# Query remainders in the normalised input's SBUF buffer instead of the shared PSUM bank

**Trace summary.** The page is one execution under the profiler, slowest core; times in us unless marked ns, Lnnn a source line. Parts: engine busy times, 40 slices in busy tenths (PEclk is TensorE's granted clock), DMA queues, the critical chain, the costliest instruction groups (busy, mean ns, idle before and its releaser), DMA issues. The chain is left out here.

```text
span 1379.9 us, 19626 instructions
## 1 busy us (share of the span) xinstructions
PE 1241.7 (90%) x5302; PEld 493.5 (36%) x5394; DVE 1233.4 (89%) x3965; ACT 1066.0 (77%) x1445; POOL 1221.8 (89%) x259
## 2 busy tenths in 40 slices
PE   3666899999999999999999999999999999998897
PEld 1111234333333434333343433333343333334343
DVE  4988999999999999999999999999999999999420
ACT  2354677979797887979798797979879797879852
POOL 2699989999999999999999999999999999999910
PEclk9876899999999999999999999999999999999999
DMA  3564445444543555454545544544454444444100
GB/s 105 148 187 112 129 113 151 120 130 126 132 137 118 133 136 138 105 145 120 133 116 143 131 126 123 135 128 131 119 154 119 120 130 124 138 121 106 54 5 11
DMA packets 89470, 167.37 MB, mean 121 GB/s; under 512 B 18192, under 2 KB 54160, under 8 KB 89360
## 3 DMA queue, kind: packets, MB, share of 16 engines
q1 hardware_dynamic: 89252, 165.82, 44.4%
q10 hardware_dynamic: 108, 0.30, 0.1%
HBM read 150.59 MB, written 15.47 MB: 120 GB/s over the span
## 5 line engine op out<-in xcount | busy, mean ns | idle before, releaser
L987 POOL TENSOR_TENSOR logits<-max_row,logits 128x4096 f32<-128x4096 f32 x128 | 1139.2, 8916 | 69.3 <-DMA max_row<-max_scratch 67.0
L810 DVE CUSTOM_DVE_ANT_0 logits<-s_bank,coeff 128x512 f32<-128x512 f32 x1024 | 690.2, 675 | 0.0
L1039 ACT ACTIVATE logits<-logits 128x1024 f32<-128x1024 f32 x512 | 507.8, 1047 | 52.1 <-POOL logits L987 50.9
L760 DVE TENSOR_SCALAR coeff<-brow,bcol 128x516 bf16<-128x516 bf16 x1024 | 482.1, 471 | 50.3 <-PE s_bank L552 36.7
L552 PE MATMUL s_bank<-mov_stack,stat_stack 128*128 128x512 bf16 x932 | 330.1, 394 | 49.9 <-DVE rowmax L810 41.6
L572 PE MATMUL aux_bank<-logits,v_pad 128*32 128x512 f32 x2048 | 268.7, 622 | 26.2 <-ACT logits L1039 16.2
L703 PE MATMUL f_bank<-hid_b,h_sb 128*128 128x512 f32 x512 | 250.7, 597 | 0.8 <-ACT hid_b L1154 0.6
L692 PE MATMUL f_bank<-hid_a,h_sb 128*128 128x512 f32 x512 | 243.8, 592 | 0.1
L552 PEld LDWEIGHTS s_bank<-mov_stack,stat_stack 128*128 128x128 bf16 x1024 | 98.0, 98 | 383.5 <-issue 195.4
L692 PEld LDWEIGHTS f_bank<-hid_a,h_sb 128*128 128x128 f32 x512 | 95.0, 190 | 86.5 <-issue 78.0
L703 PEld LDWEIGHTS f_bank<-hid_b,h_sb 128*128 128x128 f32 x512 | 93.8, 190 | 77.4 <-issue 66.5
(11 more groups left out here) (101 smaller groups left out, 912.6 us busy)
## 6 DMA issues: line engine op xcount, KB each, us to landing
max_row<-max_scratch SPq DMA_DIRECT2D x128, 512.0 KB, 4.2
brow<-bucket_scratch SPq DMA_DIRECT2D x63, 522.0 KB, 6.4
mov_stack<-q_scratch SPq DMA_DIRECT2D x192, 96.0 KB
stat_stack<-q_scratch SPq DMA_DIRECT2D x189, 96.0 KB
max_scratch<-rowmax_T SPq DMA_DIRECT2D x512, 1.0 KB
q_scratch<-q_parts SPq DMA_DIRECT2D x16, 384.0 KB, 4.7
x_in<-in_x SPq DMA_DIRECT2D x16, 256.0 KB, 3.1
q_scratch<-q_parts SPq DMA_DIRECT2D x16, 256.0 KB, 5.1
```

The costliest lines, as they stand in the source:

```text
L760: nc.vector.tensor_scalar(coeff[:, k % 3, :].rearrange("p (r n) -> p r n", r=ROW_RUNS), brow[:, h // 4 % 2, h % 4, :, 0:RUN], bcol[:, b % ...
L810: nc.vector.tensor_tensor_reduce(out=logits[:, ring(b, k), :], in0=tile_bank(k)[:], in1=coeff[:, k % 3, 0:SEQ], scale=float(E) ** -0.5, sc ...
L987: nc.gpsimd.tensor_tensor(tiles, max_row[:, m % 2].unsqueeze(2).broadcast_to([P, GROUP, ST, SEQ]), tiles, ALU.subtract).then_inc(below_max ...
L1039: nc.scalar.activation(logits[:, first:first + 2, :], logits[:, first:first + 2, :], ACT.Exp, scale=-1.0).then_inc(probs_done, 1)
```

**Old kernel.**

| | us |
|---|---|
| median of three runs | 1386.21 (1383.75 to 1386.71) |
| the profiled execution | 1381.73 |
| its span | 1379.9 |
| TensorE matmul busy | 1241.7 (90%) |
| VectorE busy | 1233.4 (89%) |
| GpSimd busy | 1221.8 (89%) |
| ScalarE busy | 1066.0 (77%) |

**Computes.**

```python
def attention(x, Wq, bq, Wv, bv, hyperplanes):        # H = 16 heads of 8, NB = 64, NH = 6
    q = (x @ Wq.T + bq).reshape(B, S, H, Dh)
    v = (x @ Wv.T + bv).reshape(B, S, H, Dh)
    qa = concatenate([q, ones((B, S, H, 1))], axis=-1)
    bits = (einsum('bshe,en->bshn', qa, hyperplanes) >= 0)
    b_hs = einsum('bshn,n->bsh', bits, 2 ** arange(NH)).transpose(0, 2, 1)
    scores = einsum('bhsd,bhtd->bhst', q, q) / sqrt(E)
    same = (b_hs[:, :, :, None] == b_hs[:, :, None, :])
    attn = softmax(scores * (NB - 2 + same), axis=-1)
    return einsum('bhst,bhtd->bhsd', attn, v)          # heads merged again

def ffn(x):                                            # 128 -> 512 -> 512 -> 512 -> 128
    h = silu(x @ w1.T * s1) * (x @ w2.T * s2)
    h = gelu(h @ h1.T * t1)
    h = gelu(h @ h2.T * t2)
    return h @ w3.T * s3

x = x + layernorm(attention(layernorm(x)))
x = x + layernorm(ffn(layernorm(x)))
```

**Change tried.** The first remainder is computed from `qT`, the query with its bias that already lies in SBUF, and is written to `x_in`; the middle part and the second remainder read it there. TensorE now waits for the two readers of the bank (the copy to `qT` and the high part) before it uses the bank again, and the load of the next input waits for the four steps instead of for the transposes. The slots of nearly all steps are set anew.

```diff
-GATE_SLOTS = (44, 45, 48, 49)
-UP_SLOTS = (46, 47, 51, 52)
-FIRST_HIDDEN_SLOTS = (56, 56, 58, 61, 62, 62, 63, 64, 64, 67, 67, 72, 72, 73, 73, 75)
-SECOND_HIDDEN_SLOTS = (77, 80, 81, 83, 83, 83, 86, 88, 88, 88, 90, 91, 92, 95, 96, 98)
-SILU_SLOTS = (44, 48)
-MULTIPLY_SLOTS = (47, 48, 52, 52)
-OUTPUT_SLOTS = (100, 103, 105, 105)
-FIRST_GELU_SLOTS = (67, 71)
-SECOND_GELU_SLOTS = (87, 96)
+GATE_SLOTS = (44, 45, 49, 50)
+UP_SLOTS = (47, 48, 51, 55)
+FIRST_HIDDEN_SLOTS = (56, 57, 58, 60, 60, 64, 64, 65, 65, 66, 68, 73, 73, 74, 75, 75)
+SECOND_HIDDEN_SLOTS = (78, 79, 80, 81, 81, 82, 87, 88, 89, 90, 90, 92, 94, 94, 98, 99)
+SILU_SLOTS = (44, 51)
+MULTIPLY_SLOTS = (48, 48, 54, 56)
+OUTPUT_SLOTS = (103, 103, 104, 105)
+FIRST_GELU_SLOTS = (65, 72)
+SECOND_GELU_SLOTS = (85, 97)
...
-X_STATS_SLOT = 2
-LATE_X_STATS_SLOT = 34
-X_MOMENTS_SLOT = 22
...
+X_STATS_SLOT = 10
+LATE_X_STATS_SLOT = 40
+X_MOMENTS_SLOT = 31
...
-Q_COPY_SLOT = 56
-Q_SLOT = 61
-Q_HIGH_SLOT = 57
...
+Q_COPY_SLOT = 59
+Q_SLOT = 59
+Q_HIGH_SLOT = 59
...
-Q_REST_SLOT = 61
-PROJ_SLOT = 25
-BITS_SLOT = 25
-Q_MIDDLE_SLOT = 58
...
+Q_REST_SLOT = 60
+PROJ_SLOT = 26
+BITS_SLOT = 26
+Q_MIDDLE_SLOT = 60
...
-Q_LOW_SLOT = 63
...
+Q_LOW_SLOT = 61
...
-EXP_SLOTS = (13, 13, 14, 16)
...
+EXP_SLOTS = (13, 13, 14, 17)
...
-Q_STORE_SLOT = 31
-FIRST_XNT_SLOT = 14
-FIRST_Q_STORE_SLOT = 32
-X_LOAD_SLOT = 0
...
+Q_STORE_SLOT = 29
+FIRST_XNT_SLOT = 9
+FIRST_Q_STORE_SLOT = 31
+X_LOAD_SLOT = 3
...
-                        sp.wait_ge(xnT_psum, p + 1)
+                        sp.wait_ge(q_part_steps, 4 * (p + 1))
                         sp.dma_start(x_in[:], x_view[p + 1]).then_inc(x_loaded, 16)
...
                     elif quad == 2 and query:
-                        pe.wait_ge(q_part_steps, 4 * (b + 3))
+                        pe.wait_ge(q_done, b + 3)
+                        pe.wait_ge(q_part_steps, 4 * (b + 2) + 1)
...
-                        pe.wait_ge(q_part_steps, 4 * p)
+                        pe.wait_ge(q_done, p)
+                        pe.wait_ge(q_part_steps, 4 * (p - 1) + 1)
...
                     if begun(p):
-                        pe.wait_ge(q_part_steps, 4 * (p + 1))
+                        pe.wait_ge(q_part_steps, 4 * p + 1)
...
                 if k == Q_REST_SLOT:
                     dve.wait_ge(q_part_steps, 4 * p + 1)
                     dve.wait_ge(q_done, p + 1)
-                    if not begun(p):
-
-                        dve.wait_ge(projection_in, 16 * PROJECTION_DMAS)
-                    nc.vector.scalar_tensor_tensor(out=aux_bank[:], in0=aux_bank[:], scalar=bq_sb[:],
-                                                   in1=q_parts[:, 0, :], op0=ALU.add,
-                                                   op1=ALU.subtract).then_inc(q_part_steps, 1)
+                    nc.vector.tensor_tensor(x_in[:].rearrange("p t e -> p (t e)"), qT[:], q_parts[:, 0, :],
+                                            ALU.subtract).then_inc(q_part_steps, 1)
                 if k == Q_LOW_SLOT:
                     dve.wait_ge(q_part_steps, 4 * p + 3)
-                    nc.vector.tensor_tensor(q_parts[:, 2, :], aux_bank[:], q_parts[:, 1, :],
+                    nc.vector.tensor_tensor(q_parts[:, 2, :], x_in[:].rearrange("p t e -> p (t e)"), q_parts[:, 1, :],
                                             ALU.subtract).then_inc(q_part_steps, 1)
...
                 if k == Q_MIDDLE_SLOT:
                     act.wait_ge(q_part_steps, 4 * p + 2)
-                    nc.scalar.copy(q_parts[:, 1, :], aux_bank[:]).then_inc(q_part_steps, 1)
+                    nc.scalar.copy(q_parts[:, 1, :], x_in[:].rearrange("p t e -> p (t e)")).then_inc(q_part_steps, 1)
```

More of the change, by code:

```diff
@@ L74 @@
 OUTPUT_BANK = 2
-PV_LAGS = (36, 36, 37, 38)
+PV_LAGS = (36, 37, 37, 38)
 COPY_LAG = 36
@@ L80 @@
 DIVIDE_LAGS = (39, 40)
-X_STATS_SLOT = 2
-LATE_X_STATS_SLOT = 34
-X_MOMENTS_SLOT = 22
[L87 to L90, removed]
+X_STATS_SLOT = 10
+LATE_X_STATS_SLOT = 40
+X_MOMENTS_SLOT = 31
+LATE_X_MOMENTS_SLOT = 40
+X_PREPARE_SLOT = 36
+LATE_X_PREPARE_SLOT = 41
+X_RSTD_SLOT = 37
 LATE_X_RSTD_SLOT = 45
-X_NORM_SLOT = 49
-XNT_COPY_SLOT = 54
+X_NORM_SLOT = 50
+XNT_COPY_SLOT = 53
 XNT_SLOT = 58
-Q_COPY_SLOT = 56
-Q_SLOT = 61
-Q_HIGH_SLOT = 57
-V_SLOT = 29
+Q_COPY_SLOT = 59
+Q_SLOT = 59
+Q_HIGH_SLOT = 59
+V_SLOT = 31
 V_ADD_SLOT = 32
-Q_REST_SLOT = 61
-PROJ_SLOT = 25
-BITS_SLOT = 25
-Q_MIDDLE_SLOT = 58
+Q_REST_SLOT = 60
+PROJ_SLOT = 26
+BITS_SLOT = 26
+Q_MIDDLE_SLOT = 60
 BCOL_SLOT = 28
 BCOL_COPY_SLOT = 28
-Q_LOW_SLOT = 63
+Q_LOW_SLOT = 61
 ROW_SLOT = 37
[L109 to L118, removed]
+ROW_COPY_SLOT = 36
+ATT_STATS_SLOT = 26
+ATT_MOMENTS_SLOT = 27
+ATT_PREPARE_SLOT = 26
+ATT_RSTD_SLOT = 29
+ATT_NORM_SLOT = 32
+RESIDUAL_SLOT = 33
+Y1_STATS_SLOT = 34
+Y1_MOMENTS_SLOT = 35
 Y1_PREPARE_SLOT = 36
-Y1_RSTD_SLOT = 39
+Y1_RSTD_SLOT = 37
 Y1_NORM_SLOT = 37
@@ L125 @@
 FFN_SLOT = 39
[L126 to L132, removed]
-EXP_SLOTS = (13, 13, 14, 16)
+END_STATS_SLOT = 49
+END_MOMENTS_SLOT = 52
+END_PREPARE_SLOT = 52
+END_RSTD_SLOT = 56
+END_NORM_SLOT = 60
+Y2_SLOT = 63
+SUB_SLOT = 13
+EXP_SLOTS = (13, 13, 14, 17)
 S_BANKS = 4
@@ L139 @@
 GT = GROUP * ST
-STORE_SLOT = 1
+STORE_SLOT = 2
 LOAD_SLOT = 7
-Q_STORE_SLOT = 31
-FIRST_XNT_SLOT = 14
-FIRST_Q_STORE_SLOT = 32
-X_LOAD_SLOT = 0
-ROW_STORE_SLOT = 43
-STACK_SLOT = 7
-FFN_LOAD_SLOT = 25
+Q_STORE_SLOT = 29
+FIRST_XNT_SLOT = 9
+FIRST_Q_STORE_SLOT = 31
+X_LOAD_SLOT = 3
+ROW_STORE_SLOT = 41
+STACK_SLOT = 9
+FFN_LOAD_SLOT = 18
 FFN_LOAD_STEP = 3
-X_RES_SLOT = 46
+X_RES_SLOT = 49
 OUT_SLOT = 63
```

**Forecast.** Several nearly full engines were taken to hold the steady stretch, with VectorE priced first. From 1386 us, 4 off for the remainders, 2 added at the start and 2 off for slots gave 1382 us, range 1372 to 1393.

**Outcome.** Change in run time: +2.1%.

The changed kernel takes 1412.22 us (median; 1410.52 to 1420.69) where the kernel before takes 1386.21 us: ratio 1.0208, 95% interval 1.0188 to 1.0229. The profiled execution has a span of 1410.4 us against 1379.9.

A forecast was written before the change was run, and what follows sets the result against it.

The forecast's parts named there:

- Both steps fall to 590 ns from SBUF, 4 us in all.: VectorE's two query-remainder steps: from 759 and 685 ns to 590 ns each, 0.27 us per batch, about 4 us in 16 batches.
- Both steps are priced in SBUF by their own length alone; what GpSimd does meanwhile is put at nothing.: VectorE's two query-remainder steps: 590 ns estimated between bounds of 470 and 685 ns, with no term for GpSimd's simultaneous work.
- The moved slots give 2 us.: Moved FFN slots: may give or take a few us of waits; counted as 2 us gained, statistics coming later.
- The strongest way to the other side: FFN and layernorm slots put PE and VectorE out of step, 0.5 us per batch; 1393 us; slower overall given 0.27.
- The later load of the second input costs 2 us at the start.: At the start, the load waits for the last remainder; bits behind statistics move first scores from 28.3 by some 2 us, once.
- TensorE's earlier right to the shared bank is worth nothing.: Shared PSUM bank: TensorE may use it earlier after the change; priced at nothing.

**Why the prediction was wrong.**

The forecast was 1382 us (1372 to 1393), a little faster; the kernel took 1412.22 us against 1386.21, ratio 1.0208 (1.0188 to 1.0229).

**The main cause.** The loss has two measured parts. The larger is the moved slots: with all new slots and the old data flow, the remainders still in PSUM, the kernel took 1403.23 us (ratio 1.0127), so the slots cost some 17 us by themselves. The smaller is one VectorE operation: a remainder with both inputs in SBUF and a GpSimd subtraction, which works in SBUF for 8.9 us, don't run together; the later one waits. In the second batch of the attention, where two GpSimd subtractions follow each other without a pause, one second remainder took 8.34 us instead of 0.69; with the remainders of that one batch back in PSUM it took 0.68 us, and the kernel 1405.59 us (ratio 1.0142), so it is worth 0.66%, about 9 us, give or take 5. 17 and 9 are 26 of the 26 to 29 us that median and ratio give.

The two parts hang together. In the steady batches the new slots give GpSimd a pause of 2.9 us, in which it waits for the normalised FFN output, and nearly all remainders run in that pause. The new data flow with the old slots took 1517.81 us, 26 of its 32 remainders over 0.8 us and each ending some 0.55 us after a GpSimd operation; and with the pause taken out of the changed kernel it took 1511.91 us, with 15 such remainders. That moved slots must cost 17 us is not shown: no other set that keeps the two engines apart was tried.

The Trainium skill states the rule, in SBUF — State Buffer, section "Who interferes with whom": "A DVE instruction with two SBUF inputs contends with a GpSimd instruction that reads SBUF". The traces agree: 8.34 us against 0.69 for the same form. By the Trainium skill's same page, section "SBUF: two separate sides", the one that starts first keeps the shared ports for its whole instruction and the other waits. The traces have it both ways: a remainder waited up to 8.6 us, and a subtraction issued during a remainder took 9.32 us instead of 8.92.

**The steps of the prediction:**

- *Both steps fall to 590 ns from SBUF, 4 us in all.* This failed. They took 693 and 686 ns in the median (759 and 685 before): 0.07 us per batch, 1 us in 16 batches. The Trainium skill has this price, in VectorE: DVE Perf Modes, section "The TRN2 errata — SBUF-src ops pay a fixed extra latency per instruction": (N+151)/0.96 ns for a 32-bit addition of two tensors, 691 ns at 512 elements. The trace agrees, with 693 for a subtraction of a 16-bit from a 32-bit operand.
- *Both steps are priced in SBUF by their own length alone; what GpSimd does meanwhile is put at nothing.* This failed, and with the moved slots, below, it decides. GpSimd was 77.57 us busy in a window of 80 us, almost all of it in subtractions of 8.9 us, and in the trace before the second remainder started inside one in every steady batch but one, with 6.3 to 7.7 us of it left. In PSUM that was free:

```profile
738.55 8.95 POOL L987 TENSOR_TENSOR logits<-max_row,logits 128x4096 f32<-128x4096 f32 x1
...
740.53 0.69 DVE L859 TENSOR_TENSOR q_parts<-aux_bank,q_parts 128x512 bf16<-128x512 f32 x1
```

- *The moved slots give 2 us.* This failed in sign: 17 us the other way. In the eleven steady batches the slots alone took 80.5 us each where the kernel before takes 79.3. The strongest way to the other side did name the slots, as putting TensorE and VectorE out of step, but at 0.5 us per batch where 1.2 were lost; whether they do it in that way is not shown. (Its sum is also off: 0.5 us in 16 batches and 2 us at the start make 1396 us, not 1393.) What in the slots costs the time is not settled. With the slots alone, taking away GpSimd's pause left the time at 1402.29 us; putting the second hidden layer's matmuls back made 1413.64 us; putting the last layernorm back lengthened GpSimd's pause to 8.4 us and made 1508.95 us. Moving that layernorm alone in the kernel before made 1411.1 us.
- *The later load of the second input costs 2 us at the start.* The first scores moved from 28.3 to 31.4 us, 3.1 us. The reason given, bits that wait behind the statistics, was not enough: with the bits at 17.9 instead of 21.8 us the first scores still came at 30.9, waiting for the query's parts to be loaded, and the time did not change beyond its interval (1414.34 us). Nor is the late start most of what the first batch of the attention lost. It ended 6.1 us later than before; with the slots alone, where the first scores came at 27.9 us, it ended 4.2 us later.
- *TensorE's earlier right to the shared bank is worth nothing.* No run spoke against it or measured it by itself.

**What to carry to other kernels.**

Before an operand of VectorE is moved from PSUM to SBUF, look at what GpSimd does at that moment: with a long GpSimd operation on SBUF, a VectorE operation of two SBUF inputs waits for its end, and the profile shows the wait as a long operation of VectorE, not as idle time; minimum, median and maximum of its group show it at once, a mean hides it. One operand left in PSUM avoids it: the same step took 0.68 us inside a subtraction. Where a schedule is tuned by hand and its engines are nearly full, as VectorE, TensorE and GpSimd here at 95 to 97% of a steady stretch, a change that needs the schedule moved must be priced with the moved schedule in the old data flow: here that alone was more than half of the loss.

**What the runs showed that was not expected.**

- The second remainder, a two-tensor subtraction of 512 elements, took the same from SBUF (686 ns) as with one operand in PSUM (685 ns).
- A blocked remainder ended 0.54 to 0.56 us after the GpSimd operation in all 45 cases over 0.8 us of three kernels: 4 in the changed one, 26 with the old slots, 15 without the pause.
- The coefficient operation of VectorE (SBUF to SBUF, 16-bit, a scalar per partition as its second operand) kept 470 ns beside the same subtractions, before and after.
- In the old data flow, putting six of the new slots back, or one row, made the kernel slower than with all of them new (1508.95 and 1413.64 us against 1403.23): the moves could not be judged one by one.
- GpSimd's pause was not a pure loss: without it the remainders met the subtractions (1511.91 us), and in the old data flow the time stayed the same without it (1402.29 us against 1403.23).
